# Moving the statistics of the next norm to chunks 3 and 4 of the first block, and the roundings of the FFN and LoRA weights behind them

## The diff under test

All of it is in the first block.

- ScalarE: the sums of the next norm came in c = 0, the squares in c = 2, four tiles in a row. Now two tiles of sums come before and two behind the rounding of i's sigmoid in c = 2, and the squares likewise in c = 3.
- The unread results of these go to `stats_bc` instead of `h`; the FFN weight row 3 is staged in `xn` instead of `stats_bc`.
- ScalarE rounds the FFN and LoRA weights after c = 3, and no more in c = 1, 2 and 3. The scaling of Wo is grouped 3 and 1 instead of 2 and 2.
- VectorE: `norm1_send` goes from the end of c = 2 to behind the scan of c = 3; the partial sums come before the first centring instead of after it; the split of FFN row 3 goes from c = 2 to the place ahead of the residuals.
- GpSimd: the four pieces of its FFN split go from before the block to the second norm of the block: two behind the power `rr`, one each behind the first and the second `rstd2`. The second norm's results in `xn` wait for them.
- The load of FFN rows 0 and 1 stands behind that of Wo.

```diff
-        for area, ks in ((3, slice(0, 2)), (6, slice(3, 4)), (4, slice(2, 3))):
-            group(area, flat(wffn_in[:, ks, :]), flat(wffn_h[:, ks, :]), flat(wffn_l[:, ks, :]))
+        for area, ks, at in ((3, slice(0, 2), NT * D - 2 * FW), (3, slice(3, 4), 0), (4, slice(2, 3), 0)):
+            group(area, flat(wffn_in[:, ks, :]), flat(wffn_h[:, ks, :]), flat(wffn_l[:, ks, :]), at=at)
...
-            sp.wait_ge(s_t1, NT)
-            load_group(G_FFN01)
...
             load_group(G_WO)
-            for g in (G_FFN3, G_FFN2, G_B):
+            sp.wait_ge(s_t1, NT)
+            for g in (G_FFN01, G_FFN3, G_FFN2, G_B):
                 load_group(g)
...
-            split_weights(G_FFN01, FFN_PIECES)
...
                 nc.gpsimd.tensor_tensor(rr[:, :], ms[:, :], minus_half[:, :], ALU.pow).then_inc(s_rr, 1)
+                if prev is None:
+                    split_ffn((0, 1))
                 for n in range(NT):
+                    if prev is None and n in (1, 2):
+                        split_ffn((n + 1,))
...
# ScalarE
                     forget(now, c)
-                    if prev is None and c == 1:
-                        split_weights(G_FFN01)
+                    if prev is None and c == 2:
+                        norm1_sums(prev, nxt, (0, 1))
+                    if prev is None and c == 3:
+                        norm1_squares(nxt, (0, 1))
...
                     put(now, c)
...
                     if prev is None and c == 1:
-                        scale_wo((0, 1))
+                        scale_wo((0, 1, 2))
                     if prev is None and c == 2:
-                        split_weights(G_FFN3)
+                        norm1_sums(prev, nxt, (2, 3))
+                    if prev is None and c == 3:
+                        norm1_squares(nxt, (2, 3))
                     output_gate(now, c)
-                    if prev is None and c == 1:
-                        scale_wo((2, 3))
-                    if prev is None and c == 3:
-                        split_weights(G_FFN2)
-                        split_weights(G_B)
...
-                    if c == 2 and prev is None:
-                        norm1_squares(nxt)
...
                     square(now, c)
-                    if c == 0 and prev is None:
-                        norm1_sums(prev, nxt)
+                    if c == 1 and prev is None:
+                        scale_wo((3,))
...
+                if prev is None:
+                    for g in (G_FFN01, G_FFN3, G_FFN2, G_B):
+                        split_weights(g)
...
# VectorE
-                if n == 0:
-                    if is_block(b, 0):
-                        dve.wait_ge(s_wlo_pool, POOL_ALL)
+                if is_block(b, 0):
+                    if n > 0:
+                        dve.wait_ge(s_wlo_pool, (2, 4, 5)[n - 1])
...
                     scan(now, c)
+                    if prev is None and c == 3:
+                        norm1_send(nxt)
...
-                    if prev is None and c == 2:
-                        split_weights(G_FFN3)
...
-                    if c == 2 and nxt is not None:
+                    if c == 2 and prev is not None and nxt is not None:
                         norm1_send(nxt)
...
                 for n in range(NT):
+                    if prev is None and n == 0:
+                        partial_sums(now)
                     if nxt is not None and n % 2 == 0:
                         norm1_centre(nxt, n // 2)
-                    if prev is None and n == 0:
-                        partial_sums(now)
...
                 if nxt is not None:
                     t1_lo(nxt, 1)
+                if prev is None:
+                    split_weights(G_FFN3)
                 residual(now, 0)
```

More of the change, by code:

```diff
@@ L229, in hgrn_lora_moe, with unread @@
             stats_bc[:, :, :, :].rearrange("p n s t -> p (n s t)"), outb[:, :, :].rearrange("p n d -> p (n d)"))]
-        def unread(b, n):
-            if is_block(b, 1):
-                return h[:, :, :].rearrange("p n e -> p (n e)")[:, 0:D]
+        def unread(n):
             return stats_bc[:, n % 2 * 2:n % 2 * 2 + 2, :, :].rearrange("p n s t -> p (n s t)")
@@ L243, in hgrn_lora_moe @@
         AREAS = [ap[:, :, :].rearrange("p n d -> p (n d)") for ap in (x1, x[1], xT, xn, outb, hw)]
-        AREAS.append(stats_bc[:, :, :, :].rearrange("p n s t -> p (n s t)"))
         GROUPS = []
@@ L351, in norm1, with split_weights @@
                 nc.gpsimd.tensor_tensor(mv1[:, :, 1], ve1[:, :], minus_half[:, :], ALU.pow).then_inc(s_rstd1, 1)
-            def split_weights(g, pieces):
+            def split_weights(g):
                 _, raw, hi, lo, _ = GROUPS[g]
-                width = raw.shape[1] // pieces
                 pool.wait_ge(s_whi, g + 1)
[L357 to L360, removed]
+                nc.gpsimd.tensor_tensor(lo, raw, hi.bitcast(F32), ALU.subtract).then_inc(s_wlo_pool, 1)
             for n in range(NT):
@@ L366, in _, with split_ffn @@
                 if n == 1:
-                    split_weights(0, 1)
-            split_weights(G_FFN01, FFN_PIECES)
+                    split_weights(0)
+            def split_ffn(pieces):
+                _, raw, hi, lo, _ = GROUPS[G_FFN01]
+                width = raw.shape[1] // FFN_PIECES
+                pool.wait_ge(s_whi, G_FFN01 + 1)
+                for i in pieces:
+                    cols = slice(i * width, (i + 1) * width)
+                    nc.gpsimd.tensor_tensor(lo[:, cols], raw[:, cols], hi[:, cols].bitcast(F32),
+                                            ALU.subtract).then_inc(s_wlo_pool, 1)
             def step(prev, now, nxt):
@@ L465, in og_hi @@
                 nc.scalar.activation(ogT_h[:, c, :], gate[:, :], ACT.Copy).then_inc(s_oghi, 1)
[L467 to L482, removed]
-                                         accum_out=sum1[:, n:n + 1]).then_inc(s_sum1, 1)
-                act.wait_ge(s_sum1, NT * b.j)
-                nc.scalar.activation(mv1[:, :, 0], sum1[:, :], ACT.Copy, scale=-1.0 / D).then_inc(s_nmean1, 1)
@@ L487, in norm1_squares, with norm1_sums @@
[L487 to L492, removed]
+            def norm1_sums(prev, b, tiles):
+                if tiles[0] == 0:
+                    act.wait_ge(s_x[b.par], 16 * (b.tb + b.par))
+                    if prev is not None and not transposed_by_pe(prev):
+                        act.wait_ge(s_t2lo, NT * prev.j + NT // 2)
+                    elif prev is not None:
+                        act.wait_ge(s_xnT, 2 * (b.j - 1))
+                for n in tiles:
+                    if n > 1:
+                        act.wait_ge(s_sum1, NT * (b.j - 1) + n - 1)
+                    nc.scalar.activation(unread(n), x[b.par][:, n, :], ACT.Copy,
+                                         accum_out=sum1[:, n:n + 1]).then_inc(s_sum1, 1)
+                if tiles[-1] == NT - 1:
+                    act.wait_ge(s_sum1, NT * b.j)
+                    nc.scalar.activation(mv1[:, :, 0], sum1[:, :], ACT.Copy, scale=-1.0 / D).then_inc(s_nmean1, 1)
@@ L493, in norm1_squares @@
+            def norm1_squares(b, tiles):
+                if tiles[0] == 0:
+                    act.wait_ge(s_nmean1, b.j)
+                for n in tiles:
+                    if n > 1:
+                        act.wait_ge(s_ssq1, NT * (b.j - 1) + n - 1)
+                    nc.scalar.activation(unread(n), x[b.par][:, n, :], ACT.Square, bias=mv1[:, n, 0:1],
                                          accum_out=ssq1[:, n:n + 1]).then_inc(s_ssq1, 1)
-                act.wait_ge(s_ssq1, NT * b.j)
@@ L495, in norm1_squares @@
-                nc.scalar.activation(ve1[:, :], ssq1[:, :], ACT.Copy, bias=EPS, scale=1.0 / D).then_inc(s_ve1, 1)
+                if tiles[-1] == NT - 1:
+                    act.wait_ge(s_ssq1, NT * b.j)
+                    nc.scalar.activation(ve1[:, :], ssq1[:, :], ACT.Copy, bias=EPS, scale=1.0 / D).then_inc(s_ve1, 1)
             def expert_inputs(b):
@@ L558, in step @@
                         t2_hi(prev, 3)
-                    if c == 2 and prev is None:
-                        norm1_squares(nxt)
-                    elif c == 2 and nxt is not None:
-                        norm1_sums(prev, nxt)
+                    if c == 2 and prev is not None and nxt is not None:
+                        norm1_sums(prev, nxt, range(NT))
                     square(now, c)
-                    if c == 0 and prev is None:
-                        norm1_sums(prev, nxt)
+                    if c == 1 and prev is None:
+                        scale_wo((3,))
                     if is_block(prev, 0) and c == 0:
@@ L574, in step @@
                     if c == 2 and prev is not None and nxt is not None:
-                        norm1_squares(nxt)
+                        norm1_squares(nxt, range(NT))
                     if prev is not None and c == 2:
                         routing_weights(prev)
+                if prev is None:
+                    for g in (G_FFN01, G_FFN3, G_FFN2, G_B):
```

(10 more changed lines are left out.)

## What the kernel has to compute

```python
x = x + attn(layernorm(x)); x = x + ffn(layernorm(x))

# attn
i = silu(x @ Wi) * sigmoid(-(x @ Wf));  a = exp(log_sigmoid(x @ Wf))
o = associative_scan(h[t] = a[t] * h[t-1] + i[t])
rms = o * rsqrt(mean(o * o, -1) + 1e-5)
out = (rms * g_norm_weight * silu(x @ Wg)) @ Wo

# ffn
out = x @ W.T;  probs = softmax(x @ gate_w.T)
topk_w, topk_idx = top_k(probs, 2);  topk_w = topk_w / sum(topk_w)
wmat = einsum(topk_w, one_hot(topk_idx)) * 16.0
lora = einsum((einsum(x, A) * wmat), B)
out = out + lora
```

## The kernel as it stood

| | before |
|---|---|
| median of 3 runs | 526.89 us (526.72 to 528.19) |
| profiled execution | 526.38 us, span 524.6 us |
| TensorE matmul busy | 515.6 us, 98% |
| VectorE busy | 416.8 us, 79% |
| ScalarE busy | 281.9 us, 54% |
| GpSimd busy | 56.0 us, 11% |
| mean granted TensorE clock | 0.996 |
| chain that ended last | TensorE 88%, VectorE 6%, DMA 3% |

### Profiler output for the unedited kernel

One profiled execution on the slowest core, in us unless ns is written; L12 is line 12 of the kernel. 1 busy time (PEld: TensorE's weight loads), 2 busy tenths in 40 slices (PEclk: granted clock), 3 DMA queues, 4 the chain that ended last, 5 costly groups with the idle time before them and its releaser, 6 DMA issues.

```text
span 524.6 us, 7248 instructions
## 1 busy us (share of the span) xinstructions
PE 515.6 (98%) x2598; PEld 440.6 (84%) x2598; DVE 416.8 (79%) x795; ACT 281.9 (54%) x620; POOL 56.0 (11%) x71
## 2 busy tenths in 40 slices
PE   7999899999999999999999999999999999999997
PEld 7878688898898888988889988889888888898887
DVE  7779997699668987789758997689966898678573
ACT  5686235521996149941699207973199623973020
POOL 3030210012000120002100020000300012000110
PEclk9999899999999999999999999999999999999999
DMA  7821040011301231012400114002140110000202
GB/s 260 324 99 43 0 161 0 33 69 46 135 2 41 81 121 40 1 42 81 161 0 1 61 62 160 1 1 102 26 156 1 41 73 8 1 1 2 80 1 80
DMA packets 15796, 34.07 MB, mean 65 GB/s; under 512 B 1680, under 2 KB 1680, under 8 KB 15632
## 3 DMA queue, kind: packets, MB, share of 16 engines
q1 hardware_dynamic: 15760, 33.61, 17.6%
HBM read 25.18 MB, written 8.42 MB: 64 GB/s over the span
## 4 chain that ended last, share of the span: by engine, by line
PE 88%; DVE 6%; DMA 3%; ACT 1%; issue 1%; SPq 0%; DVEq 0%; ACTq 0%
PE psum_m L899 10%; PE psum_m L900 10%; PE psum_m L901 10%; PE psum_f L899 5%; PE psum_f L901 5%; PE psum_f L900 5%; PE psum_i L900 5%; PE psum_i L901 5%; PE psum_i L899 5%; PE psum_g L900 5%; PE psum_g L899 5%; PE psum_g L901 5%; PE psum_t L899 3%; PE psum_t L901 3%; PE psum_t L900 3%; DMA x_seq<-in_x 2%
## 5 line engine op out<-in xcount | busy, mean ns | idle before, releaser
L899 PE MATMUL psum_m<-wffn_h,x2T_h 128*128 128x324 f32 x188 | 59.2, 315 | 0.0
L438 ACT ACTIVATE decay<-psum_f 128x512 f32<-128x512 f32 x32 | 18.6, 583 | 74.4 <-PE psum_f L901 73.9
L900 PE MATMUL psum_m<-wffn_l,x2T_h 128*128 128x324 f32 x188 | 58.3, 310 | 0.0
L901 PE MATMUL psum_m<-wffn_h,x2T_l 128*128 128x324 f32 x188 | 58.2, 310 | 0.0
L899 PE MATMUL psum_f<-xnT_h,wproj_h 128*128 128x512 f32 (+1 forms) x132 | 52.4, 397 | 2.3 <-DVE xnT_l L634 2.2
L901 PE MATMUL psum_f<-xnT_h,wproj_l 128*128 128x512 f32 (+1 forms) x132 | 51.7, 392 | 0.0
L900 PE MATMUL psum_f<-xnT_l,wproj_h 128*128 128x512 f32 (+1 forms) x132 | 51.7, 391 | 0.0
L899 PE MATMUL psum_g<-xnT_h,wproj_h 128*128 128x512 f32 x128 | 50.7, 396 | 0.3 <-DVE gate L667 0.3
L899 PE MATMUL psum_i<-xnT_h,wproj_h 128*128 128x512 f32 x128 | 50.6, 396 | 0.0
L900 PE MATMUL psum_i<-xnT_l,wproj_h 128*128 128x512 f32 x128 | 50.6, 395 | 0.0
L900 PE MATMUL psum_g<-xnT_l,wproj_h 128*128 128x512 f32 x128 | 50.6, 395 | 0.0
(11 more groups left out here) (182 smaller groups left out, 1246.4 us busy)
## 6 DMA issues: line engine op xcount, KB each, us to landing
x_seq<-in_x SPq DMA_DIRECT2D x7, 1024.0 KB, 5.4
xT<-in_xT SPq DMA_DIRECT2D x7, 1024.0 KB, 7.6
out<-outb SPq DMA_DIRECT2D x28, 256.0 KB, 2.0
stats_bc<-stats_row SPq DMA_DIRECT2D x7, 512.0 KB, 3.5
x_seq<-in_x SPq DMA_DIRECT2D x4, 256.0 KB, 3.3
x<-in_wo SPq DMA_DIRECT2D x1, 1024.0 KB, 6.2
out<-x SPq DMA_DIRECT2D x4, 256.0 KB, 2.0
x<-in_wproj SPq DMA_DIRECT2D x3, 256.0 KB, 4.0
```

Of the source, the lines that this page charges most:

```text
L438: nc.scalar.activation(decay[:, :], bank[QF][:, :], ACT.Sigmoid).then_inc(s_decay, 1)
L899: nc.tensor.matmul(dst, lh, rh, start=start and t == 0, stop=False)
L900: nc.tensor.matmul(dst, lh, rl, start=False, stop=False)
L901: last = nc.tensor.matmul(dst, ll, rh, start=False, stop=stop and t == len(terms) - 1)
```

## Forecast, written ahead of the run

TensorE was taken to bound the kernel (98% busy). Its gap grows by 1.1 + 0.4 - 0.6 = 0.9 us, and the residuals may add 0.2: 526.9 + 0.9 + 0.2 = 528.0 us, between 526.3 and 529.8.

## Timing with the edit

About level: a run takes 0.45% more time than it did.

The changed kernel takes 528.53 us (median of 20 runs, 525.07 to 529.57); the kernel before took 526.22 us beside it (20 runs, 524.49 to 528.19). The ratio is 1.0045, 95% interval 1.0032 to 1.0058: slower by about 2.3 us.

The account below looks back on a forecast made before the run.

Parts of the forecast that it names:

- one gap of TensorE decides: Before block 2's first projection: TensorE's 2.2 us wait for `xnT_l` grows by 0.9 us, set by when `stats_bc` lands.
- the send is 1.5 us late: End of block 1: statistics sent at 46.1 us at the earliest, 1.1 late, plus 0.4 for Wo work delaying chunk 3.
- 7.2 us from send to centring: Between blocks: from the transpose sending the statistics (45.06) to the first centring (52.27), 7.2 us, nearly all DMA.
- the partial sums' new place gives 0.6 us: VectorE before block 2: removing the partial sums from between centring and scaling gives 0.6 us.
- GpSimd's splits stretch the residuals, 0.2 us: Second norm: GpSimd's splits stretch VectorE's residuals; with 0.8 us of FFN split there, this may cost 0.2 us.
- the slow stretch behind the gap: TensorE after its wait for `xnT_l`: matmuls at a granted clock of 0.71 from 60 to 65 us.

## Looking back

### Why the prediction was right in its direction and its range

**Main cause.** The sums and squares of the next norm moved to chunks 3 and 4 delay the sending of its statistics (from 45.1 us to 48.8 us in the profiles of the two kernels), and TensorE, which bounds the kernel, waits 4.5 instead of 2.2 us for the second block's first operand. With the statistics put back to their old places alone, and all else of the change kept, the kernel took 523.2 us, 0.41% less than the kernel before; with the late statistics alone in the kernel before it took 528.4 us, 0.55% more. So the late send explains the whole loss and hides a gain.

**The forecast: one gap of TensorE decides, the send comes later, 528.0 us.** Right in mechanism, and 528.5 us was measured, but the nearness of the two times is partly luck. The forecast was 526.9 us, the median of three runs, plus 1.1 us. Over 20 runs the kernel before took 526.2 us, 0.7 less, and the change cost 2.3 us, twice the 1.1 forecast. The measured +0.45% also lies in the class "slower by over 0.3%", which had a chance of 0.32, and not in "within 0.3%", which had 0.58.

**The step: the send is 1.5 us late (at 46.1 us at the earliest, plus 0.4 for holding back the last chunk).** Under-sized: it came at 48.8, 3.75 us late, in the profile of the changed kernel. The 2.3 us between come from four things.
- GpSimd's power was taken at 1.0 us and took 1.86, since it ran beside VectorE's scan: +0.9. With the statistics early it took 1.02.
- The last chunk's first sigmoid was put at 40.4 us and came at 42.2: +1.8. In that profile ScalarE, which works in order, waited 2.7 us for the load of Wo with the gate's sigmoid behind it. Most of this is the execution's own: another kernel, which fills TensorE's gap with 18 matmuls that nobody reads and is the changed kernel up to 56 us, had in its profile a load of 5.0 instead of 6.4 us, the sigmoid at 40.4 as forecast and the send at 46.97, 1.9 us late. The profile of the changed kernel also began its first block 0.8 us late, and all the other profiles lie between it and that of the kernel before. With the scaling of Wo put behind the gate's sigmoid the changed kernel took 528.5 us, as without, with the last chunk at 40.8; so the order isn't shown to matter.
- The terms of the forecast add up to 46.3 and not to 46.1: +0.2.
- ScalarE's part from that sigmoid to the power was put at 5.3 us and took 4.7, since a pair of squares took 1.4 and not 1.7 us: -0.6.

**The step: 7.2 us from send to centring.** Over-sized, and this hid part of the first miss: 5.8 us. The four small stores were issued in 1.35 instead of 2.32 us, and the broadcast took 3.3 instead of 3.75. The short issue isn't chance of one execution: it took 1.35 or 1.36 us in all four profiles with a late send and 2.32 and 2.62 us in the two with an early one. Why stays open.

**The step: the partial sums' new place gives 0.6 us.** Nearly right: in the profiles 0.47 us between centring and first matmul. With late statistics and the old place TensorE idled 2.1 us for the partial sums and 2.2 us for the operand; with the new place it idled 4.5 us in one piece, and the kernels took 528.4 and 528.5 us. So no gain of the new place shows in the time there.

**The step: GpSimd's splits stretch the residuals, 0.2 us.** Wrong. From the first residual's start to the last `ve2` VectorE took 8.5 us both times; only its own FFN split grew, from 0.83 to 1.50 us. TensorE had no new wait from 70 to 80 us.

**The missing term: the clock.** The forecast knew the slow stretch behind the gap and gave the longer gap no price for it. In the profiles the first projection took 5.0 instead of 4.3 us, and 2.8 us with the gap filled. Filling it brought the kernel to 1.0021 of the kernel before, against 1.0045 as changed. So, by these ratios, about half of the loss (0.24 of 0.45%) came through the clock; the intervals are 0.13% wide to either side. The fillers themselves ended half a microsecond late, and two runs of the changed kernel that kept a clock of 0.999 took 525.1 and 525.6 us, as much as the kernel before at full clock (524.3 to 525.7). How long TensorE waited in those two isn't known. So the share may well be larger than half; it stays open.

Together, in the two profiles: 1.1 us were forecast; the send adds 2.25, the way to the centring takes off 1.40, the partial sums add 0.13, the clock adds 0.69, and 0.2 for the residuals falls away. That is 2.57 us, the growth of the profiled executions.

### What to carry to other kernels

Work that an engine has time for is not free to be moved there: ask which result of it has the longest way still to go. Statistics that need two DMA steps and four passes of VectorE should be sent first. Roundings of weights that TensorE first reads at 90.5 us (in the profile of the changed kernel) can stand behind; that part of the change was right, and with early statistics the kernel is 0.4% faster. Where the bounding engine idles before a stage, count the idle time and the slow matmuls behind it as one price. Forecast the growth apart from the base, and take the base from more than three runs where they spread by more than the growth. And before you explain a time in one profile, look at a second execution of the same program: here the load of Wo alone moved the send by more than a microsecond.

### What the runs showed of the hardware

**The clock depends on the gap, and differs between executions.** The gaps are those of the profiled executions. Behind a gap of 1.1 us every run (5 of 5) had a mean granted clock of 1.000, 523.1 to 523.8 us. In the kernel before, with 2.2 us, 9 of 14 runs had 0.999 to 1.000 (524.3 to 525.7 us) and 5 had 0.996 to 0.997 (526.0 to 526.7 us). In the changed kernel 18 of 20 runs had 0.993 to 0.997 (526.7 to 529.6 us) and the two at 0.999 took 525.1 and 525.6 us. The Trainium skill ("TensorE: Matmul & The Clock Gate", section "What's actually happening") says that a hardware block sets the share of clock pulses by how busy the array has been recently. These runs agree: with the gap filled all ten had 0.999 or 1.000.

**The low clock doesn't last for a fixed count of matmuls.** It held for 7, 10 and 13 matmuls of the next stage behind gaps of 2.2, 4.5 and 3.8 us. Nor does it always begin at the end of the gap: with the late statistics alone in the kernel before, which has two waits of 2.1 and 2.2 us, the first three matmuls behind the second wait started 0.22 to 0.31 us apart, and only then did seven run 0.43 us apart.

**GpSimd and VectorE slow each other, but not in every pair.** The power of 4 columns took 1.72 to 1.87 us where it began beside a scan. It took 1.02 us in the two kernels that send early, where it began beside a product with one input from PSUM, TensorE's result memory, and then neither it nor the product of two on-chip inputs that VectorE began meanwhile (0.69 us, as elsewhere) was slower. VectorE's scan took 1.80 instead of 1.28 us beside GpSimd's split in the kernel before, and its own split 1.50 instead of 0.83. The residuals and the batch statistics beside the same splits kept their 0.75 and 0.69 us. The Trainium skill ("GPSIMD Engine Reference", section "1. Specifications") says that GpSimd shares its interfaces to the on-chip memory (SBUF) with VectorE and contends with VectorE instructions that have two inputs there. The scan and the split are such, and the residual reads one of its inputs from PSUM: there the traces agree. The product beside the end of the power is also such and wasn't slowed; no run here shows why.
